# Two tiles instead of four finished on VectorE, the last unit's tiles in another order, first product's waits split

### What does this kernel compute?

```python
# layer 0: additive attention, masked by adj, then elu
Wh_l = leaky_relu((h @ W_l).reshape(B, H, N, d), 0.2)
Wh_r = leaky_relu((h @ W_r).reshape(B, H, N, d), 0.2)
e = Wh_l @ a + swapaxes(Wh_r @ a, 2, 3)
att = softmax(where(adj > 0, e, NEG)); out = elu((att @ Wh_r).reshape(B, N, H * d))
x = layernorm(x + out)
# layer 1: e = leaky_relu(s1 + s2), masked by adj
h = einsum('bnf,hfo->bhno', x, W)
e = leaky_relu((h @ a1)[..., :, None] + (h @ a2)[..., None, :], 0.2)
attn = softmax(where(adj > 0, e, NEG_INF)); out = concat_heads(attn @ h)
x = layernorm(x + out)
```

### Which lines change?

Unit 14 of the second graph is now treated like all others, with four tiles on ScalarE and GpSimd; only the last unit (15) has two tiles finished on VectorE. That unit takes its tiles in the order 2, 3, 0, 1, so that those finished on VectorE are tiles 0 and 1 of the half. The statistics of the last four tiles are taken over four heads first (ready after half of the units) and over four heads at the end. Tiles 5 and 7 are normalised on VectorE, tiles 4 and 6 on ScalarE. In first0 the high product no longer waits for the low parts, and there are 20 warm-up transposes instead of 16. The ORDER lists of all engines change in many places; only the ends and the first line are shown.

```diff
     "tensor": (
-        "first0 project0*3 turn_w1*2 project0 turn_w1*2 turn_a project0*4 weigh_w1 project0 turn_top0 weigh_w1 "
...
-        "sums1*3 all1 spread sums1 all1 sums1*3 spread all1 sums1*2 all1 sums1 all1 sums1*5 "),
+        "first0 project0*3 turn_a turn_w1*2 project0 turn_w1*2 project0*4 weigh_w1 project0 turn_top0 weigh_w1 "
...
+        "spread all1 sums1 all1 sums1*3 spread all1 sums1*2 all1 spread sums1*2 all1 sums1*2 all1 sums1*2 all1 sums1*4 "),
     "scalar": (
...
-        "all1 moments1 all1 divide1 norm1*2 evict1*2 moments1 divide1*2 norm1*5 "),
+        "evict1*4 divide1 all1 moments1 evict1*2 all1 evict1*2 norm1 all1 divide1 evict1*2 moments1 divide1*2 norm1*7 "),
     "vector": (
...
-        "gates*4 shift1 total1 gates*6 total1 shift1 finish1*2 most1*2 total1 finish1 total1 finish1 rest1*2 shift1 most1 "
-        "rest1 most1 shift1 rest1 shift1 norm_last "),
+        "stats1 total1 gates*2 total1 gates*6 shift1*2 total1 gates*4 most1*2 total1 most1*2 total1 finish1 total1 "
+        "finish1 rest1*2 shift1 rest1*2 shift1*2 norm_last*2 "),
     "gpsimd": (
...
-        "combine1*3 add1*2 scale1 add1 combine1 scale1 combine1 add1 combine1 add1 combine1 add1*2 scale1*3 "),
+        "add1 combine1*2 add1 combine1*2 add1*2 scale1 add1 combine1 scale1 add1 combine1*3 add1*3 scale1*3 "),
...
-        "finish1": [(1, (14, 2)), (1, (14, 3)), (1, (15, 2)), (1, (15, 3))],
+        "finish1": [(1, (15, 2)), (1, (15, 3))],
...
-        "norm_last": [(1, 7)],
+        "norm_last": [(1, 5), (1, 7)],
...
 
         def tiles(m):
 
-            return 2 if m >= B * U - 2 else TH
+            return 2 if m == B * U - 1 else TH
+
+        def late_norm(b, t):
+
+            return b == B - 1 and t in (T - 3, T - 1)
+
+        def first_tile(m):
+
+            return 2 if m == B * U - 1 else 0
 
         def gated_sum(M):
 
...
 
         def evictions(m):
 
-            return 2 * m + 2 if m < B * U - 2 else B * U + m - 1
+            return 2 * m + 2 if m < B * U - 1 else 2 * m + 1
 
         def late(b, k):
 
...
                 sp.dma_start(x_res[:, s, :], x1_d[b].rearrange("(p t) f -> p t f", t=T)[:, t, :]).then_inc(x_loaded[s], 16)
 
             def norm1(b, t):
-                if b == B - 1 and t == T - 1:
-                    sp.wait_ge(last_normed, 1)
+                if late_norm(b, t):
+                    sp.wait_ge(last_normed, (t - TH + 1) // 2)
                 else:
-                    sp.wait_ge(normed, (B + b) * T + t + 1)
+                    sp.wait_ge(normed, (B + b) * T + t + 1 - sum(late_norm(b, i) for i in range(t)))
                 sp.dma_start(out[b].rearrange("(p t) f -> p t f", t=T)[:, t, :], x_res[:, slot(b, t), :]
                              ).then_inc(stored[slot(b, t)], 16)
 
...
                 pool.tensor_tensor(e[:, :, 0:2, :], e[:, :, 0:2, :], e[:, :, 2:4, :], ALU.add).then_inc(ev2_ready, 1)
                 pool.wait_ge(ax_ready, (b * T + n // 2 + 1) * TH)
                 pool.wait_ge(ev2_ready, m + 1)
-                pool.tensor_tensor(e[:, :, 0:2, :], e[:, :, 0:2, :], ax[n // 2 % 2][:, 0:tiles(m), head, :, :], ALU.add).then_inc(ax_added, 1)
+                pool.tensor_tensor(e[:, :, 0:2, :], e[:, :, 0:2, :], ax[n // 2 % 2][:, first_tile(m):first_tile(m) + tiles(m), head, :, :], ALU.add).then_inc(ax_added, 1)
                 pool.wait_ge(ax_added, m + 1)
                 pool.tensor_tensor(e[:, :, 2, :], e[:, :, 0, :], e[:, :, 1, :], ALU.add).then_inc(tot_ready, 1)
 
...
                     for t in range(half * TH, (half + 1) * TH):
                         pool.wait_ge(x_loaded[slot(b, t)], 16 * residual_loads(b, t))
                 pool.wait_ge(y_ready, m + 1)
-                s = slot(b, half * TH)
+                s = slot(b, half * TH + first_tile(m))
                 r = x_res[:, s:s + tiles(m), h * d:(h + 1) * d]
                 pool.tensor_tensor(r, r, ev[m % EV][:, 0:tiles(m), 3, 0:d], ALU.add).then_inc(res_ready, 1)
 
...
                 h, half, _ = unit(b, n)
                 m = b * U + n
                 M = m * TH + i
-                t = half * TH + i
+                t = half * TH + first_tile(m) + i
                 act.wait_ge(gated, M + 1)
                 if i == 0:
                     if m - EV + 1 > 0:
...
                 h, half, head = unit(b, n)
                 m = b * U + n
                 M = m * TH + i
-                t = half * TH + i
+                t = half * TH + i - 2
                 e = ev[m % EV][:, i, :, :]
                 r = x_res[:, slot(b, t), h * d:(h + 1) * d]
-                c = 2 * (n - U + 2) + i - 1
+                c = i - 1
                 dve.wait_ge(res_ready, m - EV + 1)
                 dve.wait_ge(gated, M + 1)
                 dve.wait_ge(ax_ready, (b * T + n // 2 + 1) * TH)
                 o = gated_sum(M)[:, 0:4 * C].rearrange("p (a c) -> p a c", a=4)
                 dve.scalar_tensor_tensor(out=e[:, 0:2, :], in0=o[:, 2:4, :], scalar=fac[b][:, 2, t, h:h + 1],
-                                         in1=ax[n // 2 % 2][:, i, head, :, :], op0=ALU.mult, op1=ALU.add).then_inc(last_gated, 1)
+                                         in1=ax[n // 2 % 2][:, i - 2, head, :, :], op0=ALU.mult, op1=ALU.add).then_inc(last_gated, 1)
                 dve.wait_ge(last_gated, c)
                 dve.tensor_tensor(e[:, 0:2, :], o[:, 0:2, :], e[:, 0:2, :], ALU.add).then_inc(last_added, 1)
                 dve.wait_ge(last_added, c)
...
                 dve.reciprocal(rden[m % EV][:, 0:tiles(m)], ev[m % EV][:, 0:tiles(m), 2, d]).then_inc(rden_ready, 1)
 
             def most1(b, t):
-                dve.wait_ge(res_ready, b * U + U - 2)
-                dve.bn_stats(stats_last[:, t - TH, 0, :], x_res[:, slot(b, t), 0:(H - 2) * d]).then_inc(most_ready, 1)
+                dve.wait_ge(res_ready, b * U + U // 2)
+                dve.bn_stats(stats_last[:, t - TH, 0, :], x_res[:, slot(b, t), 0:Q * d]).then_inc(most_ready, 1)
 
             def rest1(b, t):
                 n = (B + b) * T + t
                 g = n // 2
-                if t >= TH + 2:
+                if t < TH + 2:
+                    dve.wait_ge(res_ready, b * U + U - 1)
                     dve.wait_ge(last_done, t - TH + 1)
                 else:
                     dve.wait_ge(res_ready, b * U + U)
                 dve.wait_ge(normed, 2 * (g - 2))
-                dve.bn_stats(stats_last[:, t - TH, 1, :], x_res[:, slot(b, t), (H - 2) * d:]).then_inc(stats_ready, 1)
+                dve.bn_stats(stats_last[:, t - TH, 1, :], x_res[:, slot(b, t), Q * d:]).then_inc(stats_ready, 1)
                 dve.wait_ge(stats_ready, counted(n + 1))
                 dve.wait_ge(most_ready, t - TH + 1)
                 dve.bn_aggr(mv[g % 3][:, n % 2, :], stats_last[:, t - TH, :, :].rearrange("p a c -> p (a c)")).then_inc(mv_ready, 1)
...
                 dve.tensor_scalar(r, r, mv[i][:, 1, 0:1], rstd[i][:, 1:2], ALU.subtract, ALU.mult).then_inc(last_normed, 1)
 
             def stats1(b, t):
-                if b == B - 1 and t >= TH + 2:
-                    dve.wait_ge(last_done, t - TH + 1)
-                else:
-                    dve.wait_ge(res_ready, b * U + U - (2 + 2 * b if t < TH else 0))
+                dve.wait_ge(res_ready, b * U + U - (2 if t < TH else 0))
                 statistics((B + b) * T + t, x_res[:, slot(b, t), :])
 
             run("vector", {"load_w0": load_w0, "split_x": split_x, "mask": mask, "score": score, "split_w1": split_w1, "turn_a": turn_a, "low_w1": low_w1, "top0": top0,
...
         def _(pe):
             pe.wait_ge(ident_ready, 2)
 
-            for _ in range(16):
+            for _ in range(20):
                 pe.transpose(ps_xt[:, 0, :], ident[:, :], ident[:, :])
 
             def first0(_, __):
                 for n, k in ((0, 0), (1, 0), (0, 1), (0, 2), (0, 3), (1, 1), (1, 2), (1, 3)):
+                    pe.wait_ge(w0_hi_ready, k + 1)
+                    if k == 0:
+                        pe.wait_ge(xT_hi_ready, n + 1)
+                    hi, lo, y = xT_hi[n], xT_lo[n], ps_four[:, n, :]
+                    pe.matmul(y, hi[:, k, :], w0_hi[:, k, :], start=(k == 0), stop=False)
                     pe.wait_ge(w0_ready, k + 1)
                     if k == 0:
                         pe.wait_ge(xT_lo_ready, n + 1)
-                    hi, lo, y = xT_hi[n], xT_lo[n], ps_four[:, n, :]
-                    pe.matmul(y, hi[:, k, :], w0_hi[:, k, :], start=(k == 0), stop=False)
                     pe.matmul(y, hi[:, k, :], w0_lo[:, k, :], start=False, stop=False)
                     mm = pe.matmul(y, lo[:, k, :], w0_hi[:, k, :], start=False, stop=(k == KC - 1))
                     if k == KC - 1:
...
                     pe.wait_ge(ax_ready, B * U * 2)
                 elif i % 2 == 0 and M // 2 - 1 > 0:
                     pe.wait_ge(ev_ready, M // 2 - 1)
+                c = (i + first_tile(m)) % TH
                 for u in range(T):
```

(2 more changed lines are left out.)

### Where does the old version spend its time?

How to read it: one execution, slowest core, us unless ns; L and a number is a source line. 1 busy time by engine, 2 the same in 40 slices (tenths; PEclk the granted TensorE clock), 3 DMA queues, 4 the chain that set the end, 5 groups by cost and what they waited for, 6 DMA issues and landing times.

```text
span 389.0 us, 7903 instructions; the slowest of 8 cores (384.8 to 389.0 us)
## 1 busy us (share of the span) xinstructions
PE 371.5 (95%) x2816; PEld 357.0 (92%) x2816; DVE 304.3 (78%) x586; ACT 261.5 (67%) x737; POOL 264.9 (68%) x270
## 2 busy tenths in 40 slices
PE   5999999999999999999999999999999999999980
PEld 4788788999999998999999999999999999999970
DVE  2266679988868752257799898999999999989984
ACT  4365254065572764676558788789998979877994
POOL 2424377577826265544549889989999999979683
PEclk9999999999999999999999999999999999999995
DMA  7879858613469816152000000000000510100114
GB/s 188 196 215 217 202 172 222 170 49 111 106 186 246 215 58 186 32 121 44 0 3 2 1 2 3 0 2 3 1 2 27 144 49 0 57 0 3 55 55 162
DMA packets 19898, 34.09 MB, mean 88 GB/s; under 512 B 6034, under 2 KB 6034, under 8 KB 19860
## 3 DMA queue, kind: packets, MB, share of 16 engines
q1 hardware_dynamic: 17556, 25.21, 24.3%
q10 hardware_dynamic: 2304, 8.39, 7.7%
HBM read 25.20 MB, written 8.39 MB: 86 GB/s over the span
## 4 chain that ended last, share of the span: by engine, by line
PE 90%; DMA 3%; DVE 2%; POOL 1%; ACT 1%; issue 1%; SPq 0%; POOLq 0%; ACTq 0%; DVEq 0%
PE ps_ax L1261 16%; PE ps_four L1285 16%; PE ps_y L1285 15%; PE ps_y L1188 11%; PE ps_ax L1188 5%; PE ps_four L1136 3%; PE ps_four L1137 2%; PE ps_four L1138 2%; PE ps_y L1220 2%; PE ps_y L1219 2%; PE ps_y L1218 2%; PE ps_y L1212 2%; PE ps_y L1214 2%; PE ps_y L1213 2%; PE ps_four L1244 2%; DMA hh<-adjT 2%
## 5 line engine op out<-in xcount | busy, mean ns | idle before, releaser
L1034 DVE SCALAR_TENSOR_TENSOR gate<-ps_four,fac,at 128x512 fp32r<-128x512 f32 x256 | 171.6, 741 | 10.2 <-PE ps_y L1285 8.3
L1261 PE MATMUL ps_ax<-xs,at 128*128 128x260 f32 x512 | 73.5, 286 | 0.0
L1285 PE MATMUL ps_four<-xs,gate 128*128 128x260 f32 x512 | 69.1, 283 | 0.0
L1261 PEld LDWEIGHTS ps_ax<-xs,at 128*128 128x128 f32 x512 | 66.9, 188 | 1.5 <-issue 0.4
L1285 PE MATMUL ps_y<-xs,gate 128*128 128x260 f32 x496 | 66.4, 282 | 0.0
L1285 PEld LDWEIGHTS ps_four<-xs,gate 128*128 128x128 f32 x512 | 65.1, 188 | 0.6 <-DVE gate L1034 0.2
L1285 PEld LDWEIGHTS ps_y<-xs,gate 128*128 128x128 f32 x496 | 62.6, 188 | 0.2
L819 ACT ACTIVATE ax<-ps_ax,fac 128x130 f32<-128x130 f32 x128 | 40.4, 372 | 21.0 <-PE ps_ax L1261 20.8
L620 POOL TENSOR_TENSOR xs<-xw,xs 128x1040 fp32r<-128x1040 f32 x16 | 35.9, 2244 | 16.7 <-ACT xs L804 16.7
L634 POOL TENSOR_TENSOR ev<-ev 128x520 f32<-128x520 f32 (+1 forms) x32 | 34.8, 1088 | 10.4 <-ACT ev L840 10.3
L637 POOL TENSOR_TENSOR ev<-ev,ax 128x520 f32<-128x520 f32 (+1 forms) x32 | 37.9, 1186 | 5.4 <-ACT ax L819 1.2
(11 more groups left out here) (175 smaller groups left out, 829.1 us busy)
## 6 DMA issues: line engine op xcount, KB each, us to landing
hh<-adjT ACTq DMA_DIRECT2D x16, 512.0 KB, 5.4
x_res<-x_scratch SPq DMA_DIRECT2D x24, 256.0 KB, 5.7
hh<-xT SPq DMA_DIRECT2D x16, 256.0 KB, 6.6
x_res<-x SPq DMA_DIRECT2D x16, 256.0 KB, 5.1
x_scratch<-x_res SPq DMA_DIRECT2D x16, 256.0 KB, 2.2
out<-x_res SPq DMA_DIRECT2D x16, 256.0 KB, 2.2
x_res<-W_r SPq DMA_DIRECT2D x4, 256.0 KB, 6.5
x_res<-W SPq DMA_DIRECT2D x4, 256.0 KB, 7.9
```

What stands on the lines that cost most here:

```text
L1034: ins = dve.scalar_tensor_tensor(out=gate[m % 2][:, u, :], in0=ps_b[m % 2], scalar=fac[b][:, 0, u, h:h + 1], in1=at32[:, u, half * NH:(hal ...
L1261: mm = pe.matmul(ps_ax[:, 0:4 * C], at32[:, u, c * P:(c + 1) * P], xs[:, s:s + 2, u, 2:4, :].rearrange("p s a c -> p s (a c)"), start=(u = ...
L1285: mm = pe.matmul(gated_sum(M)[:, 0:4 * C], gate[m % 2][:, u, i * P:(i + 1) * P], xs[:, (b * H + h) % Q, u, :, :].rearrange("p a c -> p (a ...
```

### How long did it take before?

| what | before |
|---|---|
| time, median of 3 runs | 391.71 us (389.89 to 392.06) |
| profiled execution, its own time | 390.96 us |
| its span (slowest core) | 389.0 us; the cores 384.8 to 389.0 |
| busy in the span | TensorE 371.5 us (95%), VectorE 304.3, GpSimd 264.9, ScalarE 261.5 |
| TensorE's share of the chain that ended last | 90% |
| TensorE busy, 140 to 370 us | 229.2 of 230.0 us |
| TensorE busy, 370 to 378 and 378 to 389 us | 7.70 of 8.00 and 0.00 of 11.00 us |
| granted TensorE clock, 5 to 10, 10 to 15, 15 to 20 us | 0.84, 0.50, 0.98 of full |
| share of the DMA engines busy, 20 to 30, 30 to 40, 40 to 50, 50 to 60 us | 0.58, 1.03, 0.90, 0.49 |

### Faster or slower?

New time over old: 1.0067, so slower.

The changed kernel takes 393.33 us (median of 5 runs, 393.19 to 394.12) beside 390.59 us of the kernel before in the same comparison: a ratio of 1.0067, 95% interval 1.0039 to 1.0094. It is slower by 2.7 us. (The 391.71 us known beforehand were the median of three of the five runs behind the 390.59.) The profiled execution took 393.43 us, its slowest core 391.7 us.

A forecast was written before the change was run, and what follows sets the result against it. TensorE was taken to bound nearly the whole span; 391.7 us less 1.4 at the start plus 0.2 at the end gave about 390.5 us. The forecast was 390.4 us, range 387.6 to 392.6.

The forecast's parts named there:

- TensorE bounds nearly the whole span, so the ends are what the change can touch: Whole kernel: only the first products and the 11 us after TensorE's last product were taken as open to change.
- The start: about 1.4 us was foreseen: First products: 0.43 us from one product leaving the chain plus 2.4 us from the clock, halved to about 1.4 us.
- a clock that stays at full: First products: 12 products cost 0.23 instead of 0.43 us, a further 2.4 us gained; a little over even odds.
- The half that was written off to the adjacency loads: After the start: adjacency loads of 6 and 7 us on the chain up to 75 us let only half the gain pass.
- about 0.2 us slower: End: fewer VectorE finishes and shorter statistics offset GpSimd combining four tiles and seven ScalarE normalisations; net about 0.2 us slower.
- The way to slower that was named: Clock drops as before, and seven normalisations from 380.5 on push the last store back 2 us: 393.7 us; slower 0.14.

### Why was the prediction wrong?

The main cause of the loss is the reordered lists in the middle of the kernel, which the prediction left out of its sum, together with the new end, which it had at 0.2 us. On one chip the start with its lists, but with the middle and the end as before, took 393.07 us, 0.28% less than the kernel before, and the whole change took 394.39 us, 0.18% more. Middle and end together thus cost 0.46%, 1.8 us. The traces tell the two apart, in the mean of the cores: from the first sum of layer 0 to the last product it took 318.2 us in four kernels with the new lists and 316.9 in the six with the old ones, and from there to the end 12.5 us with the new end and 11.6 with the old. On another chip, the change with its middle lists put back, from the first sums of layer 0 to the last units, took 391.33 us beside 391.59 for the kernel before (ratio 0.9989, where the whole change had 1.0067 in its first comparison).

- **The forecast, 390.4 us with a range of 387.6 to 392.6, was wrong in direction and range**: it took 393.33 us. The sum behind the forecast gives 390.5 (391.7 less 1.4 plus 0.2), and it sets out from a median of three runs; over five the kernel before took 390.59.
- **"TensorE bounds nearly the whole span, so the ends are what the change can touch" is the step that failed.** The change also reordered TensorE's list in the middle, and there TensorE stood still where an entry that had to wait was ahead of work that was ready. The first turning (transposition) of layer 1's input was put one sum, 1.9 us, earlier, while its load landed only 0.5 us sooner after the first sum than before. TensorE waited there for up to 2.3 us on a core (0.7 in the mean; before, nothing); the projections then waited up to 0.9 us, 0.5 in the mean, for the low halves of that input from VectorE. In the five kernels with these lists TensorE was idle for 1.75 to 2.29 us between 60 and 185 us, in the six without them for 0.87 to 1.12. The old order is not free of the wait: in four of the other five kernels with it single cores waited there for 0.2 to 1.6 us, in the mean of the cores at most 0.3. The rows for this were there to be asked: the load of the first tile landed at most 2.6 us before its turning on every core of the kernel before, and 0.2 or 0.3 us before it on three of them.
- **The start: about 1.4 us was foreseen, and 1.3 us was measured for the start alone** (388.67 us beside 390.5, by the ratio of the runs), but that the two agree is in part luck. The term was half of 2.8 us, most of it from a clock that stays at full. That mechanism was right: of the 23 spacings between the first products, 10 per core were 0.43 us instead of 0.23 before the change and 1 after it, which makes 1.8 of the 2.2 us by which these products ended earlier. In the comparison with the start alone it was 2, beside 6 in another kernel with the old start, and the first products ended only 1.2 us earlier. The half that was written off to the adjacency loads was not lost there: all of the 1.2 us was still there at the first sums.
- **That gain met a wait that the prediction did not name.** The last slice of layer 1's weights landed between 17.3 and 26.6 us by core (before, between 19.7 and 23.6, ahead of TensorE on all), and the earlier TensorE, whose list also had the turning of layer 1's vectors moved forward, waited for these loads: 3.5 us on the slowest core of the profile, 1.0 in the mean. It explains that core, where the first sums began at 62.5 us (58.2 in the mean). It is not the main cause: without half of that load the ratio stayed at 1.0070.
- **The end: "about 0.2 us slower" was mis-sized.** The offsetting was right: the last normalisation ends 7.6 us after the last product in both kernels. Not in the sum were the stores: nine instead of six are issued after TensorE's last product, and over all traces the stretch from that product to the end is 0.9 us longer with the new end. The end alone cost 0.17%, 0.7 us, with an interval that just reaches no change. That the added stores are what lengthens the stretch is argued from their number; no run changed them alone.
- **The way to slower that was named**, 393.7 us by a clock that falls as before and a last store pushed back 2 us, came near the time by other causes: the clock did hold, on seven of eight cores, and the last store was issued 8.0 us after the last product, as before.

What stays open is the size. The same changed kernel stood at 1.0067 in one comparison and at 1.0018 in another, where the kernel before took 393.91 us and TensorE waited 0.1 us per core for layer 1's vectors and weights instead of 1.0; what that wait is worth in the time of the slowest core was not measured. The changed start and the changed end, with all lists as before, stood at 1.0030, where their separate ratios give 0.9983: some loss can arise without the new lists, perhaps from the meeting of start and end, and no run settles it. The waits of the middle and the end's stores were not timed apart, since the kernel that joined the changed lists to the old end had a wait of its own (2.9 us for an eviction at the join, 399.11 us).

### What carries over to other kernels?

In a kernel whose busiest engine runs a fixed list, a new order is a change like any other: for each entry that moves forward, look up when its data lands on all cores, not on one, and keep it behind at least that. A gain at the start is worth what the next load lets through, so the landing times of the loads behind it belong in the sum. At the end, count the stores that are still to go out after the last product as well as the arithmetic. And where a column of the profile gives a clock, check it against the spacing of equal products.

### What did the runs show of the hardware?

- Loads of one kernel land far apart on the eight cores: the last of four 256 KB slices of layer 1's weights, issued between 12.4 and 16.4 us, landed between 17.3 and 26.6 us. The Trainium skill, page "HBM Reference", section "Specifications (TRN2)", says that pairs of cores share a memory and its bandwidth; that bears on it, but the runs do not show which core was slowed by which.
- After TensorE had stood for 2.8 us, waiting for a load, products started 0.43 us apart until 31 us, where they had been 0.23 us apart before it (2.4 GHz); the mean granted clock from 20 to 30 us was 0.73. In the kernel that joined the changed lists to the old end, the same followed a wait of 2.94 us: eight products took 2.07 us, at a granted clock of 0.50.
- The profile's column for the granted clock can read 1.00 where products run at half rate: before the change, from 10 to 15 us, on core 7, with products 0.43 us apart.
- On one chip the granted clock fell to 0.81 on all eight cores, for 4 to 15 us from 17 to 23 us on, in each of three traces; the other eight traces do not show it.
- The time of the kernel before differed between chips, 390.5, 391.59 and 393.91 us, by as much as the changes studied here.
